# Attention2's output products in plain float32: two column halves, weights as they are loaded, and the copy of the outputs on ScalarE

### What does this kernel compute?

```python
HEADS, KV_HEADS, HEAD_DIM, hidden = 32, 8, 128, 512
q = rms_norm((latents @ Wq).heads(32), q_norm_w)
k = rms_norm((context @ Wk).heads(8), k_norm_w)
v = (context @ Wv).heads(8)
# each key/value head serves 4 query heads
p = softmax(q @ k.T * HEAD_DIM ** -0.5)
out = (p @ v).merge_heads() @ Wo        # Wo: 4096 x 512, float32
x = x + out
```

### Which lines change?

The output product for g up to 6 is now a plain float32 one. The four heads' outputs are copied once, by ScalarE, to a tile `OXC` without doubling; heads 0 and 1 are summed in rows 0 to 63 of the bank and heads 2 and 3 in rows 64 to 127, each product with 64 standing columns. The weights stream as loaded, so that their splits (ScalarE, GpSimd) are gone, and with them the low part of the outputs on VectorE. The load of piece g of Wo (g = 1 to 6) now stands in iteration g, behind the output product g - 1; it stood one iteration earlier, behind the split of the piece before it. Its release is TensorE's product, not the split.

```diff
--- before.py
+++ after.py
@@ -87,7 +87,7 @@
 
 SLOT = 2048
 
-POOL_SHARE = {"w_gu": 0, "w_dn": 0, "w_k2": 0, "w_o4": 1, "w_xk": 1}
+POOL_SHARE = {"w_gu": 0, "w_dn": 0, "w_k2": 0, "w_xk": 1}
 
 
 FIRST = ("A", "w_gu", 0)
@@ -177,7 +177,7 @@
         return {"lo_A": 1}
     if k in ("V", "PV", "q"):
         return {"g_full": 1, "g_done": 1, "hi": 1}
-    if k in ("Wo", "Wp", "PP", "gate", "qmm", "ck", "cpv", "rl", "fold4"):
+    if k in ("Wo", "PW", "PP", "gate", "qmm", "ck", "cpv", "rl", "fold4"):
         return {"g_full": 1, "g_done": 1}
     if k == "xnT":
         return {"t_full": 1, "t_done": 1, "hi": 1}
@@ -373,9 +373,6 @@
         return [("QP", pair), *of_queries(2 * pair + 2)] if pair else []
 
 
-    def of_output(g):
-        return split(("B", "w_o4", g), 2)
-
     def weights(slot, array, g):
         return [("W", (slot, array, g))] if g < n_kv else []
 
@@ -401,27 +398,26 @@
            *s0, *s1, *x0, *r0, *x1, *r1,
            ("KN", 0, 1), ("KT", 1), ("KN", 1, 1)]
     second = split(("C", "w_v4", 1), 2)
-    plain = n_kv - 2
+    last = n_kv - 1
     for g in range(n_kv):
         (s0, x0, r0), (s1, x1, r1) = scores(g + 1)
 
-        b = of_output(g) if g < plain else []
         keys = split(("C", "w_xk", 0), 2)
         brought = {half - 1: [("PK", 0), ("SC", 0), ("PK", 1), ("SC", 1)], half + 1: [("SC", 2), ("PK", 3)],
                    half + 2: [("SC", 3), ("PK", 4)]}.get(g, [])
         if g == n_kv - 1:
 
-            out += [("T", 2 * g), ("DM", 2, 0), ("Wp", g - 1), ("T", 2 * g + 1), ("DM", 2, 1), ("SC", 4), ("PK", 5), ("ck", 1),
+            out += [("T", 2 * g), ("DM", 2, 0), ("Wo", g - 1), ("T", 2 * g + 1), ("DM", 2, 1), ("SC", 4), ("PK", 5), ("ck", 1),
                     ("PP", g), ("DS", 3), ("PK", 6), ("DM", 3, 0), ("ck", 2), ("DM", 3, 1), ("SC", 5), ("fold4",)]
             continue
         out += [("T", 2 * g), *s0, ("T", 2 * g + 1), *s1, *([("QR", 3)] if g == 4 else []), *x0, *x1, *(scaled(g - half - 1) if g > half else []), *r0, *r1,
                 *([("Wo", g - 1)] if g else []), *of("KT", g + 2), *([("W", ("E", "w_o4", n_kv - 1)), ("PK", 2)] if g == half + 1 else []),
-                *(second if g == 2 else []), *b, *([("W", ("B", "w_o4", g + 1))] if g < plain else []),
+                *(second if g == 2 else []), *([("W", ("B", "w_o4", g))] if 0 < g < last else []),
                 *([("DS", g - half)] if g >= half else []),
                 *projected(g), *(keys[2 * (g - half):2 * (g - half) + 2] if g >= half else []),
                 *([("ck", 0)] if g == half + 2 else []),
                 *([("W", ("C", "w_xk", 0))] if g == 2 else []), *fill(g),
-                *([("QR", g // 2 + 1)] if g in (0, 2) else []), ("PV" if g < plain else "PP", g), *brought]
+                *([("QR", g // 2 + 1)] if g in (0, 2) else []), ("PW", g), *brought]
     return out + followed(5, [[]]) + [("ck", 3)]
 
 
@@ -557,7 +553,8 @@
             k_nat = [sb(scope, f"k_nat{i}", [P, KVT, 4, HD]) for i in range(2)]
             VX4 = [VX4_0, pair(scope, "VX4_1", [P, KVT, D])]
             KX4 = pair(scope, "KX4", [P, KV])
-            OX4 = sb(scope, "OX4", [P, 4, 2 * OWN], F32R)
+            OXC = sb(scope, "OXC", [P, 4, OWN])
+            sb(scope, "beside_OXC", [P, 4, OWN])
             QX4 = [pair(scope, "QX4_0", [P, OWN4]), (sb(scope, "QX4_1_hi", [P, OWN4], F32R), low_odd)]
             prob4 = [sb(scope, f"prob4{i}", [P, KV]) for i in range(2)]
             k_ss = [sb(scope, f"k_ss{i}", [P, 4]) for i in range(2)]
@@ -629,12 +626,6 @@
 
         def f32(ap):
             return ap.bitcast(F32)
-
-        def hi_half(stacked):
-            return stacked[:, :, 0:OWN]
-
-        def lo_half(stacked):
-            return stacked[:, :, OWN:2 * OWN]
 
         def both_halves(ap):
 
@@ -1034,14 +1025,14 @@
                             kk = (3 * half + m_) * P
                             m = nc.tensor.transpose(t[:, m_ * P:m_ * P + P], probs(block, u)[:, kk:kk + P], ident[:, :])
                         m.then_inc(sem("t_full"), 1)
-                elif k in ("PV", "PP"):
+                elif k in ("PV", "PW", "PP"):
                     n = step[1]
 
                     pe.wait_ge(sem("t_done"), turned_at[4 * n + 3 if block == 2 else 2 * n + 1])
                     g = bank_g()
                     heads_out[0] = c.at("g_done", 1)
-                    out_hi[0] = c.at("hi", 1)
                     if block == 2:
+                        out_hi[0] = c.at("hi", 1)
                         kv = n // (GROUPS * 2 // KV_HEADS[2])
                         v, pt, o = over(VX, lambda t: t[:, :, kv * HD:kv * HD + HD]), PT[n % 2], g
                     else:
@@ -1058,22 +1049,16 @@
                               over(w_, lambda t: t[:, (2 * half + h) * D:(2 * half + h) * D + D])) for h in range(2)]
                     low_last(g, group, ((0, 0), (0, 1)), (sem("g_done"), heads_out[0]), (1, 0)).then_inc(sem("g_full"), 1)
                 elif k == "Wo":
-                    w_ = weights("B")
-                    pe.wait_ge(sem("g_done"), heads_out[0])
-                    g = bank_g()
-                    for h in range(4):
-                        for part in range(2):
-                            m = nc.tensor.matmul(g, OX4[:, h, :], w_[part][:, h * D:h * D + D], start=h + part == 0,
-                                                 stop=h == 3 and part == 1)
-                    m.then_inc(sem("g_full"), 1)
-                elif k == "Wp":
 
                     pe.wait_ge(sem("g_done"), heads_out[0])
                     pe.wait_ge(sem("dma_B"), landed["w_o4", step[1]])
                     g = bank_g()
                     summed[0] = c.at("g_done", 1)
-                    for h in range(4):
-                        m = nc.tensor.matmul(g, OXP[:, h, :], raw["B"][:, h * D:h * D + D], start=h == 0, stop=h == 3)
+                    for h in range(2):
+                        for half in range(2):
+                            head = 2 * half + h
+                            m = nc.tensor.matmul(g[half * OWN:half * OWN + OWN, :], OXC[:, head, :], raw["B"][:, head * D:head * D + D],
+                                                 start=h == 0, stop=h == 1)
                     m.then_inc(sem("g_full"), 1)
                 elif k == "fold4":
 
@@ -1342,11 +1327,12 @@
                         copy(turned_probs(block, u, 0, half), src, ACT.Copy).then_inc(sem("hi"), 1)
                 elif k == "PV":
                     act.wait_ge(sem("g_full"), c.at("g_full", 1))
-                    g = G[c.even("g_full")]
-                    if block == 2:
-                        copy(OX[0][:, step[1] % 2, :], g, ACT.Copy).then_inc(sem("hi"), 1)
-                    else:
-                        copy(hi_half(OX4), g[:, 0:OWN4].rearrange("p (h n) -> p h n", n=OWN), ACT.Copy).then_inc(sem("hi"), 1)
+                    copy(OX[0][:, step[1] % 2, :], G[c.even("g_full")], ACT.Copy).then_inc(sem("hi"), 1)
+                elif k == "PW":
+
+                    act.wait_ge(sem("g_full"), c.at("g_full", 1))
+                    act.wait_ge(sem("g_done"), c.at("g_done"))
+                    copy(OXC[:, :, :], by_head(G[c.even("g_full")][:, 0:OWN4]), ACT.Copy).then_inc(sem("g_done"), 1)
                 elif k == "gate" and step[1] == TT - 1:
                     act.wait_ge(sem("e_bias"), 1)
                     for tt in range(TT):
@@ -1566,12 +1552,8 @@
                         hi_, lo_ = (turned_probs(block, u, part, half) for part in range(2))
                         split_lo(lo_, src, hi_, "t_done", more=half + 1)
                 elif k == "PV":
-                    g = G[c.even("g_full")]
-                    if block == 2:
-                        hi_, lo_ = (t[:, step[1] % 2, :] for t in OX)
-                        split_lo(lo_, g, hi_, "g_done")
-                    else:
-                        split_lo(lo_half(OX4), g[:, 0:OWN4].rearrange("p (h n) -> p h n", n=OWN), hi_half(OX4), "g_done")
+                    hi_, lo_ = (t[:, step[1] % 2, :] for t in OX)
+                    split_lo(lo_, G[c.even("g_full")], hi_, "g_done")
                 elif k == "Wo" and block == 2:
                     tt = step[1] % 2
                     dve.wait_ge(sem("g_full"), c.at("g_full", 1))
@@ -1591,10 +1573,6 @@
                     dve.wait_ge(sem("g_full"), c.at("g_full", 1))
                     g = G[c.even("g_full")][:, 0:OWN4].rearrange("p (h n) -> p h n", n=OWN)
                     nc.vector.tensor_copy(both_halves(OXP[:, :, :]), twice(g)).then_inc(sem("g_done"), 1)
-                elif k == "Wp":
-                    dve.wait_ge(sem("g_full"), c.at("g_full", 1))
-                    dve.wait_ge(sem("g_done"), c.at("g_done"))
-                    tt_(acc4[0:OWN], G[c.even("g_full")][0:OWN], acc4[0:OWN], ALU.add).then_inc(sem("g_done"), 1)
                 elif k == "fold":
                     dve.wait_ge(sem("d_full"), c.at("d_full"))
```

### Where does the old version spend its time?

One profiled execution on the slowest core, in us unless ns is written; L12 is line 12 of the kernel. 1 busy time (PEld: TensorE's weight loads), 2 busy tenths in 40 slices (PEclk: granted clock), 3 DMA queues, 4 the chain that ended last, 5 costly groups with the idle time before them and its releaser, 6 DMA issues.

```text
span 678.1 us, 9762 instructions; the slowest of 8 cores (666.4 to 678.1 us)
## 1 busy us (share of the span) xinstructions
PE 642.6 (95%) x3634; PEld 525.6 (78%) x3634; DVE 446.1 (66%) x810; ACT 339.4 (50%) x762; POOL 120.5 (18%) x122
## 2 busy tenths in 40 slices
PE   6799999999999999999999999999999898899996
PEld 2599788888888988898987688886686767778763
DVE  6777747777776686677687567625456518977633
ACT  3556436566665565566665244535777526511101
POOL 1100001222222121222222000000334215600000
PEclk8999999999999999999999899999999988899999
DMA  8566600311111111110203155414251715666910
GB/s 210 179 186 192 212 1 15 111 63 62 63 63 63 63 62 63 63 62 23 103 1 125 44 205 187 122 63 170 81 187 62 245 67 221 235 251 217 293 41 8
DMA packets 16573, 79.45 MB, mean 117 GB/s; under 512 B 2384, under 2 KB 3664, under 8 KB 9616
## 3 DMA queue, kind: packets, MB, share of 16 engines
q1 hardware_dynamic: 16528, 78.84, 35.0%
HBM read 78.70 MB, written 0.13 MB: 116 GB/s over the span
## 4 chain that ended last, share of the span: by engine, by line
PE 74%; DVE 14%; issue 6%; ACT 4%; DMA 2%; POOL 0%; SPq 0%; ACTq 0%; POOLq 0%; DVEq 0%
PE banks L785 16%; PE banks L787 16%; PE banks L786 16%; PE banks L1035 7%; PE banks L803 5%; PE banks L1124 3%; PE banks L807 2%; PE banks L991 2%; DVE w_A_lo L1532 2%; PE banks L1133 2%; PE banks L1066 1%; DVE nbias L1557 1%; DVE PT_lo L1387 1%; ACT w_A_hi L1255 1%; DVE w_B_lo L1532 1%
## 5 line engine op out<-in xcount | busy, mean ns | idle before, releaser
L1773 POOL TENSOR_SCALAR prob<-prob,rinv 128x768 f32<-128x768 f32 x80 | 73.8, 925 | 333.4 <-DVE rinv L1561 333.3
L1342 ACT ACTIVATE PT_hi<-banks 128x384 fp32r<-128x384 f32 x160 | 70.3, 491 | 60.9 <-PE banks L1035 60.6
L1387 DVE TENSOR_TENSOR PT_lo<-banks,PT_hi 128x384 fp32r<-128x384 f32 x160 | 81.2, 547 | 1.5 <-ACT PT_hi L1342 1.3
L1335 ACT ACTIVATE prob<-banks,nbias 128x768 f32<-128x768 f32 x80 | 72.5, 906 | 13.1 <-DVE nbias L1557 12.3
L1557 DVE TENSOR_REDUCE nbias<-banks 128x1 f32<-128x768 f32 x80 | 75.1, 940 | 2.6 <-PE banks L787 2.5
L1035 PE MATMUL banks<-ident,prob 128*128 128x128 f32 x480 | 68.0, 277 | 9.2 <-DVE PT_lo L1387 8.2
L1035 PEld LDWEIGHTS banks<-ident,prob 128*128 128x128 f32 x480 | 54.0, 141 | 14.4 <-issue 9.7
L785 PE MATMUL banks<-KX_hi,QX_hi 128*128 128x512 f32 (+1 forms) x160 | 56.5, 353 | 1.5 <-DVE QX_lo L1548 1.5
L786 PE MATMUL banks<-KX_lo,QX_hi 128*128 128x512 f32 (+1 forms) x160 | 54.7, 342 | 0.0
L787 PE MATMUL banks<-KX_hi,QX_lo 128*128 128x512 f32 (+1 forms) x160 | 54.6, 341 | 0.0
L785 PE MATMUL banks<-PT_hi,VX_hi 128*128 128x512 f32 (+1 forms) x144 | 52.8, 367 | 0.0
(11 more groups left out here) (289 smaller groups left out, 1549.9 us busy)
## 6 DMA issues: line engine op xcount, KB each, us to landing
raw_B<-in_w_o SPq DMA_DIRECT2D x15, 1024.0 KB, 5.2
raw_A<-in_w_q SPq DMA_DIRECT2D x12, 1024.0 KB, 5.7
scale<-in_scale_w SPq DMA_DIRECT2D x6, 1024.0 KB, 6.5
raw_A<-in_w_ex SPq DMA_DIRECT2D x4, 1024.0 KB, 5.0
raw_B<-in_w_ex SPq DMA_DIRECT2D x4, 1024.0 KB, 5.0
raw_A<-in_w_gu SPq DMA_DIRECT2D x6, 512.0 KB, 3.8
raw_Q<-in_w_q SPq DMA_DIRECT2D x3, 1024.0 KB, 9.6
pk<-in_packed_w SPq DMA_DIRECT2D x6, 512.0 KB, 6.9
```

What stands on the lines that cost most here:

```text
L1335: copy(probs(block, u)[:, :], S[u % 2], ACT.Exp, bias=nbias[:, u % 4:u % 4 + 1], accum_out=rsum[:, u % 4:u % 4 + 1]).then_inc(sem("exp"), 1)
L1342: copy(turned_probs(block, u, 0, half), src, ACT.Copy).then_inc(sem("hi"), 1)
L1387: tt_(dst, src, f32(hi_), ALU.subtract).then_inc(sem(done), 1)
L1773: nc.gpsimd.tensor_scalar(p[:, :], p[:, :], rinv[:, u % 4:u % 4 + 1], 1.0, ALU.mult, ALU.mult)\
```

### How long did it take before?

| what | value |
|---|---|
| median of 3 runs | 674.94 us (674.65 to 675.61) |
| profiled execution, its own time | 679.98 us |
| span of the slowest core in it (core 2) | 678.1 us |
| spans of the 8 cores | 666.4 to 678.1 us |
| granted TensorE clock, mean by core | 0.985 (core 2) to 0.997 |
| PE busy | 642.6 us, 95% |
| PE weight loads busy | 525.6 us, 78% |
| VectorE busy | 446.1 us, 66% |
| ScalarE busy | 339.4 us, 50% |
| GpSimd busy | 120.5 us, 18% |
| HBM read | 78.70 MB |

### What did the forecast say?

Attention2 was taken as bound mostly by TensorE, with holes where a transfer or VectorE comes late. Gains of 4 us on any core and some 3 us more on the slowest gave 668.5 us, range 664.5 to 672.5.

### Did it help?

Change in run time: +0.61%.

The changed kernel took 679.21 us (median; 678.17 us the lowest), 1.0061 times the kernel before (95% interval 1.004 to 1.0082): slower by 0.6%, where 668.5 us was forecast. Times here are medians of all executions; the ratios leave out those in which the cores of one die ran at a lower clock throughout.

What follows compares the result with a forecast made beforehand.

Steps and rivals of the forecast that it cites:

- I take off 1 us for a wait: Loads of output weights six and seven, one step later: 1 us subtracted from the gain for a wait.
- The sixth and seventh of the eight: Output weight pieces said to load one step later; 1 us was taken off for a wait.
- The other side: Slower, chance 0.07: the late loads miss their step twice and the pause lowers the clock, about 677 us.
- 4 us were forecast on any core: TensorE's chain in attention2: 0.5 + 0.5 + 1.9 + 0.7 + 0.3, near 4 us.
- the 0.5 us of the first products: First output products: four float32 ones take 1.79 instead of 1.88 us, 0.1 us a step, 0.5 in the sum.
- The 0.5 us of the sixth: Sixth output product, which took 2.36 us: a gain of about 0.5 us from the half-column float32 form.
- The seventh gave 1.8 us: Seventh output product, already plain weights in full columns at 3.70 us: 1.9 us were to go.
- The last two terms: 0.7 us for VectorE work, where ScalarE's copy replaces a VectorE copy, and 0.3 us for the outputs' low half.
- The earlier release of SyncE: Loads released by TensorE, not after SyncE's 88.7 us wait for splits: late query weights go, up to 5.8 us on that core.
- the 3 us put down for the slowest core: Slowest core, last query weights no longer late: some 3 us beyond the 4 us on any core.
- the whole sum of 7: Whole forecast gain on the slowest core: 4 us as on any core and some 3 us more.
- mostly off it: The output weights' splits, 12 on GpSimd and 12 on ScalarE, said to lie mostly off the chain.

### Why was the prediction wrong?

**The main cause.** The change loads each piece of the output weights into one slot, when the product of the piece before it has ended; before, a piece had been copied out of the slot by its split, so the next could load one iteration earlier. Two loads then landed after TensorE wanted them: it stood 3.26 and 4.64 us on the slowest core and ran on at a lower clock (3.68 us for a product that takes 1.87). With a second slot, that is, the loads one iteration earlier and the products unchanged, the kernel took 0.9953 times the time before instead of 1.0061 times. The late loads cost 1.1%, more than the change gave.

**The step that failed** is "I take off 1 us for a wait" for late loads. The starts of the last query projection, of the sixth and seventh output product and of the eighth, on core 3 of the kernel before (core 3 is the slowest of the changed kernel, and was undisturbed before):

```profile
537.19 3.58 PE banks L991 x16
...
579.49 2.23 PE banks L1066 x8
587.45 3.70 PE banks L1076 x8
...
600.42 3.43 PE banks L1087 x8
```

On this core the stretch from the first to the last of these starts took 63.2 us before, 69.6 us in the changed kernel, and 60.3 us with the second slot: the late loads cost 9.3 us where 1 us was put down. 7.9 us are the two pauses. The lower clock behind them made the two products 2.9 us longer than 1.87 us each, while with the second slot one of the two took 2.46 us as well, so 2.3 us of that are the pauses'. Against it TensorE waited 1 us less for VectorE (3.4 us, and 4.4 us with the second slot).

The prediction named no length for these loads and no load ahead of them. It should have added up what stands ahead in the queue: 3 MB of packed weights and scales are issued from 552.43 us on, ahead of piece 4, the fifth (issued at 558.33), and 1.5 MB ahead of piece 5, the sixth (issued at 575.47). The products of these pieces were wanted 8.5 and 6.3 us after the issue. Loads of the usual 5.1 us would have been in time, but these took 11.7 and 10.8 us. The Trainium skill ("DMA: Bandwidth & Descriptors", "Queues, rings and completion order") says that each DMA engine consumes the descriptors of a ring in their order; the landing times agree, and in a run with 1.5 MB moved from ahead of each of the two to behind it, they took 5.4 and 7.1 us, and their pauses went.

**How much of the miss this is.** The measured time lies 10.7 us above the forecast. By the two ratios the late loads are some 7.3 us of it. With them gone, the kernel would stand at 0.9953 times 674.94, about 671.8 us; this estimate is 3.3 us above the forecast, and the further steps below account for a part of that rest.

**Which pieces were late.** The sixth and seventh of the eight were suspected. On the slowest core the fifth and sixth came late; the fifth was not suspected, though its load moved by one iteration too. The seventh was late by 1.15 to 1.71 us on four other cores. On the slowest core it was in time only because TensorE paused before: with the fifth and sixth moved ahead in the queue, every core paused 1.2 to 4.5 us for the seventh, and the kernel took 1.001 times the time before.

**The other side was named and given 0.07.** Late loads that miss twice with a pause that lowers the clock, 677 us, is what happened, at 679.2 us. The loads that stand ahead were in the trace of the kernel before as well (SyncE's instructions on core 3; raw_B is Wo's slot), and would have borne a much greater chance:

```profile
543.78 0.33 SPq L741 DMA_DIRECT2D raw_B<-in_w_o  x1
551.42 0.33 SPq L757 DMA_DIRECT2D pk<-in_packed_w  x1
551.84 0.38 SPq L760 DMA_DIRECT2D scale<-in_scale_w  x1
552.31 0.38 SPq L757 DMA_DIRECT2D pk<-in_packed_w  x1
552.78 0.38 SPq L760 DMA_DIRECT2D scale<-in_scale_w  x1
565.58 0.33 SPq L741 DMA_DIRECT2D raw_B<-in_w_o  x1
```

There, the fifth piece was issued 7.6 us ahead of the 3 MB, at 543.78 us; one iteration later puts it behind them. The sixth, at 565.58 us, had 13.9 us until its product.

**The gain of the products was forecast a little too high, and from partly wrong terms.** 4 us were forecast on any core; the stretch on core 3 became 2.9 us shorter with the second slot. The half-column form took 1.87 us a product and not 1.79, so the 0.5 us of the first products did not come (they took 1.88 us as fp32r). The 0.5 us of the sixth did not come either: it took 2.23 us before and 2.46 us with the second slot, both times behind a wait of TensorE for VectorE (2.80 and 2.45 us), with a granted clock of 0.59 and 0.58 in 576:580. The seventh gave 1.8 us (3.70 to 1.87), as forecast. The last two terms, 0.7 us for VectorE's low parts and 0.3 us for the copy, show in TensorE's waits for VectorE on core 3 in 538:608 (us, times, longest; first two before, then the second slot): 5.8 us became 4.4 us. No run separates the two terms.

```profile
PE banks L1035 <- DVE PT_lo L1387: 5.2, 2, 2.8
PE banks L1035 <- DVE KX_lo L1525: 0.6, 1, 0.6
PE banks L1029 <- DVE PT_lo L1377: 4.4, 2, 2.5
```

That the product form does not cost the 0.6% is shown by the two runs that keep it, with the second slot and with pieces 1 to 6 not loaded: both are 0.5% faster than the kernel before.

**The earlier release of SyncE did what was said of it in the trace.** The forecast was that the late query weights, for which the slowest core stood 2.76 us before it ran that projection in 6.66 us, would be in time once the loads wait for TensorE and not for GpSimd's splits. In the changed kernel the projection takes 3.58 us on all eight cores, with no pause before it. Its weights are issued at 520.33 and 520.75 us on core 3, where they were issued at 524.93 and 525.44 us on the same core before. No run changes this release alone.

**But it was worth less in the metric** than the 3 us put down for the slowest core. Even with pieces 1 to 6 of Wo not loaded the time was 0.5% under the kernel before, so about 3 us came of the whole sum of 7. One reason stands in the trace before: the 2.76 us and the 6.66 us were read from an execution of 679.98 us, 5.0 us above the median, and the three other cores that paused there stood 1.12 to 1.84 us and ran the projection in 3.65 us. That this accounts for the whole difference is not shown. Cores still differ in span (663.6 to 669.5 us in the profile with pieces 1 to 6 not loaded); I have not settled which wait makes the slowest core there.

**GpSimd's and ScalarE's work was off the chain only in part.** That these splits were mostly off it held on the slowest core. On cores 1 and 6 of the kernel before, the chain goes over two pairs of GpSimd's splits (5.55 and 5.14 us on core 1) with the load of a Wo piece between them. With 31 and 11 us less work on the two engines, VectorE's dequantisation still takes 3.52 us on the chain (3.53 before), beside a split of another weight on GpSimd; where GpSimd is idle, from 590 us on, the same two instructions take 1.3 us (1.28 for the ones at 604.75).

### What carries over to other kernels?

A split or a copy that looks like waste may also be the second buffer: it frees the slot the weights land in. Before removing it, write down for each load when it is now issued, how many bytes stand ahead of it in the queue, and when its product wants it. When a pause is repaired, look for the next load of the same chain, which may have been late as well and hidden. Here two repairs of the order won 0.5% on the changed kernel, and the second buffer alone, without them, 1.1%.

### What did the runs show that I had not expected?

- Queueing is free when it is early: the load of piece 6 took 11.1 us in the run with the second slot (core 3), with no pause at all, and 10.1 us in the run with both loads put ahead (core 5), with a pause of 4.4 us.
- Four plain float32 products in two column halves (64 standing columns, 512 streamed) take 1.87 us at full clock, the same as eight fp32r products of 128 standing columns (1.88 us). In full columns, four plain ones took 3.70 us (3.43 us for the eighth piece).
- 6 MB fewer transfers a core changed nothing in the time once no product waited: 0.9952 beside 0.9953.
